# The last stage of a four-stage network: its residual and LayerNorm moved between engines, its steps reordered

**Profile.** The page is one execution under the profiler, slowest core; times in us unless marked ns, Lnnn a source line. Parts: engine busy times, 40 slices in busy tenths (PEclk is TensorE's granted clock), DMA queues, the critical chain, the costliest instruction groups (busy, mean ns, idle before and its releaser), DMA issues. The chain is left out here.

```text
span 2514.2 us, 57678 instructions
## 1 busy us (share of the span) xinstructions
PE 2240.3 (89%) x16717; PEld 1536.6 (61%) x16717; DVE 1934.7 (77%) x4478; ACT 1576.9 (63%) x4330; POOL 1187.2 (47%) x2155
## 2 busy tenths in 40 slices
PE   5999999999999999989899479999999999957666
PEld 3777777777777777766556345555555555535444
DVE  6778777787777777865555478888888888669997
ACT  6666666676666666654323258888887887724443
POOL 4444444444444444437511345565565555245665
PEclk9999999999999999999999789999999999978987
DMA  9100000000000000001122100000000000000000
GB/s 275 34 1 0 0 0 0 0 0 0 0 0 0 0 0 0 0 1 38 55 73 71 34 7 7 5 6 6 4 6 6 6 4 5 2 2 15 15 15 21
DMA packets 55754, 44.87 MB, mean 18 GB/s; under 512 B 6592, under 2 KB 48768, under 8 KB 55680
## 3 DMA queue, kind: packets, MB, share of 16 engines
q1 hardware_dynamic: 48176, 29.58, 4.1%
q0 software_dynamic: 6016, 13.64, 1.8%
q10 hardware_dynamic: 1488, 0.74, 0.1%
HBM read 24.02 MB, written 19.92 MB: 17 GB/s over the span
## 5 line engine op out<-in xcount | busy, mean ns | idle before, releaser
L493 POOL TENSOR_TENSOR a_probs<-a_probs,a_rden 128x256 f32<-128x256 f32 (+1 forms) x512 | 412.3, 826 | 610.1 <-DVE a_rden L580 610.1
L426 ACT ACTIVATE a_probs<-a_masked,a_nmax 128x128 f32<-128x128 f32 (+1 forms) x1024 | 451.7, 447 | 3.9 <-DVE a_nmax L574 0.9
L1677 DVE TENSOR_REDUCE q_nmax<-ps 128x2 f32<-128x512 f32 x512 | 346.2, 688 | 65.5 <-PE ps L1286 63.3
L569 DVE TENSOR_TENSOR a_masked<-ps,a_mask 128x768 f32<-128x768 f32 x256 | 245.2, 958 | 144.2 <-PE ps L287 142.5
L412 ACT ACTIVATE a_qkT<-ps 128x512 f32<-128x512 f32 x256 | 151.8, 593 | 312.7 <-PE ps L277 312.7
L1440 ACT ACTIVATE gate_up<-ps 128x512 f32<-128x512 f32 x512 | 297.2, 605 | 52.1 <-PE ps L1311 44.1
L574 DVE TENSOR_REDUCE a_nmax<-a_masked 128x2 f32<-128x256 f32 (+1 forms) x512 | 259.2, 548 | 8.9
L287 PE MATMUL ps<-a_qkT 64*128 64x128 f32 (+1 forms) x2048 | 237.1, 350 | 2.6 <-ACT a_qkT L412 0.5
L1286 PE MATMUL ps<-pool_a 128*128 128x256 bf16 x1024 | 199.7, 278 | 43.3 <-DVE q_nmax L1677 33.9
L297 PE MATMUL ps<-ident,a_probs 128*128 128x128 f32 x1536 | 209.7, 273 | 1.0 <-POOL a_probs L493 0.9
L297 PEld LDWEIGHTS ps<-ident,a_probs 128*128 128x128 f32 x1536 | 183.7, 141 | 27.4 <-POOL a_probs L493 2.0
(11 more groups left out here) (281 smaller groups left out, 4759.6 us busy)
## 6 DMA issues: line engine op xcount, KB each, us to landing
sorted_x<-pool_a SPq DMA_DIRECT2D x5, 1024.0 KB, 10.5
e_x<-sorted_x SPq DMA_DIRECT2D x80, 64.0 KB, 1.8
sorted_y<-e_y POOLq DMA_DIRECT2D x40, 128.0 KB, 2.2
x_all<-in_x SPq DMA_DIRECT2D x8, 512.0 KB, 7.4
gate_up<-in_gate_up SPq DMA_DIRECT2D x1, 4096.0 KB, 15.2
out<-f_o SPq DMA_DIRECT2D x32, 128.0 KB, 1.8
sorted_x<-b_rows,slot POOLq DMA_INDIRECT x64
sorted_x<-pool_a SPq DMA_DIRECT2D x16, 64.0 KB, 1.5
```

Of the source, the lines that this page charges most:

```text
L426: e = act.activation(probs[:, c % 2, g, part], masked[:, c % 2, g, part], ACT.Exp, bias=nmax[:, c % 2, w, g:g + 1], accum_out=den[:, c % 2 ...
L493: g.tensor_tensor(part, part, spread(rden[:, c % 2, w, :], (w + 1) * P), ALU.mult).then_inc(p_ok, 1)
L569: v.tensor_tensor(masked[:, c % 2], b_s[:, :, 0:COLS], across(row, 2), ALU.add).then_inc(masked_ok, 1)
L1677: v.tensor_reduce(nmax[:, :, h], b_rows[h % 2].rearrange("p (w t) -> p w t", w=WIN), AX.X, ALU.max, negate=True).then_inc(max_ok, 1)
```

**Starting point.**

- median of 3 runs: 2515.84 us (2515.22 to 2519.47)
- the profiled execution's own time: 2516.09 us
- span of its profile: 2514.2 us
- first and last start of the output's instructions (line 1859): 2255.8 and 2511.3 us
- busy in the whole span: PE 89%, DVE 77%, ACT 63%, POOL 47%

**Computes.**

```python
def fp4_quant_dequant(x):            # blocks of 16 along the last dim
    scale = jnp.max(jnp.abs(xb), axis=-1, keepdims=True) / 6.0
    scale = jnp.maximum(scale, jnp.float32(1e-12))
    xn = xb / scale
    idx = jnp.searchsorted(_MID, jnp.abs(xn))
    q = _GRID[idx] * jnp.sign(xn) * scale
...
def _L1_ffn_ref(x, w_gate, w_up, w_down):      # H, I = 128, 352
    gate = fp4_linear(x, w_gate)
    y = fp4_linear(x, w_up)
    h = jax.nn.silu(gate) * y
    return fp4_linear(h, w_down)
...
x = _layernorm(x + _L1_ffn_ref(x, ...), axis=-1)
```

**Modification.** The residual: before the down product, `narrow` starts each half of the PSUM bank with a product of the identity and x, so that the sum comes out of TensorE. VectorE's `finish` is gone. ScalarE copies the sum out of PSUM and sums the rows in the same instruction (`take_y`, `accum_out`), GpSimd makes minus the mean (`negate_mean`), ScalarE sums the squared deviations (`square_deviations`), and GpSimd's `deviation` is one operation shorter. The steps: VectorE finds the scales of x four steps ahead and rounds three ahead (three and two before); TensorE transposes x two steps ahead in a place of its own (`turn_x`); GpSimd scales h back at the head of the next step and divides h behind its work on x; ScalarE's order is new. The first and last steps of the pipeline are written out to match. The diff, without the declarations, the prologues and the loop bounds:

```diff
             @block.tensor
-                def widen(n):
+                def turn_x(n):
                     pe.wait_ge(x_ok, n + 1)
                     for j in range(2):
                         k = pe.transpose(b_xT[:, j * P:(j + 1) * P], x[:, j, :], m.ident[:])
                     k.then_inc(xT_ps, 1)
+
+                def widen(n):
                     pe.wait_ge(xT_ok, n + 1)
...
-                def narrow(n):
+                def turn_h(n):
                     pe.wait_ge(hq_ok, n + 1)
                     wait(pe, hT_ok, n)
...
+                def narrow(n):
+                    wait(pe, y_ok, n)
+                    for j in range(2):
+                        row = times(pe, n, 2) + j
+                        pe.matmul(b_y[:, j * D:(j + 1) * D], m.ident[:], m.x_all[:, bass.ds(row, 1), :], start=(j == 0), stop=False,
+                                  skip_group_check=True)
                     pe.wait_ge(hT_ok, n + 1)
-                    wait(pe, y_ok, n)
                     for j in range(2):
                         for c, (lo, hi) in cuts:
                             mm = pe.matmul(b_y[:, j * D:(j + 1) * D], hT[0:hi - lo, j, c * P:(c + 1) * P], m.ff_down[0:hi - lo, c, :],
-                                           start=(c == 0), stop=(c == 2))
+                                           start=False, stop=(c == 2), skip_group_check=True)
                     mm.then_inc(y_ps, 1)
 
                 def step(n, q):
                     if there(n, 1):
                         widen(n + 1)
                     if there(n, -1):
+                        turn_h(n - 1)
+                    if there(n, 2):
+                        turn_x(n + 2)
+                    if there(n, -1):
                         narrow(n - 1)
 
             @block.scalar
-                def activate(n, q):
+                def keep_xT(n):
                     act.wait_ge(xT_ps, n + 1)
                     act.activation(xT[:], b_xT[:, 0:2 * P], ACT.Copy).then_inc(xT_ok, 1)
+
+                def activate(n, q):
                     act.wait_ge(gu_ps, n + 1)
...
+                def take_y(n, q):
+                    act.wait_ge(y_ps, n + 1)
+                    for w in range(2):
+                        k = act.activation(s[:, q, w, :], b_y[:, w * D:(w + 1) * D], ACT.Identity, accum_out=row_sum[:, q, w:w + 1])
+                    k.then_inc(y_ok, 1)
+
+                def square_deviations(n, q):
+                    act.wait_ge(mean_ok, n + 1)
+                    for w in range(2):
+                        k = act.activation(off[:, w, :], s[:, q, w, :], ACT.Square, bias=less_mean[:, q, w:w + 1],
+                                           accum_out=square_sum[:, q, w:w + 1])
+                    k.then_inc(square_ok, 1)
...
                 def step(n, q):
+                    if there(n, -2):
+                        take_y(n - 2, q)
+                    if there(n, -3):
+                        layernorm_out(n - 3, 1 - q)
+                    if there(n, -2):
+                        square_deviations(n - 2, q)
+                    if there(n, 3):
+                        magnify_x(n + 3)
                     if there(n, 1):
                         activate(n + 1, 1 - q)
                     magnify_h(n)
                     if there(n, -1):
                         keep_h(n - 1)
-                    if there(n, 3):
-                        magnify_x(n + 3)
-                    if there(n, -3):
-                        layernorm_out(n - 3, 1 - q)
+                    if there(n, 2):
+                        keep_xT(n + 2)
 
             @block.gpsimd
-                def deviation(n):
-
-                    c = times(g, n, 3)
-                    g.wait_ge(var_ok, n + 1)
+                def negate_mean(n, q):
+                    g.wait_ge(y_ok, n + 1)
+                    g.tensor_tensor(less_mean[:, q, :], row_sum[:, q, :], by_d[:], ALU.mult).then_inc(mean_ok, 1)
+
+                def deviation(n, q):
+
+                    c = times(g, n, 2)
+                    g.wait_ge(square_ok, n + 1)
                     wait(g, o_ok, n)
-                    g.tensor_tensor(veps[:], mv[:, :, 1], m.ln_eps[:, 0:2], ALU.add).then_inc(chain_g, 1)
+                    g.sem_inc(gate_g, 1)
+                    g.tensor_scalar(veps[:], square_sum[:, q, :], 1.0 / D, LN_EPS, ALU.mult, ALU.add).then_inc(chain_g, 1)
                     g.wait_ge(chain_g, c + 1)
                     g.tensor_tensor(rs[:], veps[:], m.half2[:, 0:2], ALU.pow).then_inc(chain_g, 1)
                     g.wait_ge(chain_g, c + 2)
-                    g.tensor_tensor(bias[:], mv[:, :, 0], rs[:], ALU.mult).then_inc(chain_g, 1)
-                    g.wait_ge(chain_g, c + 3)
-                    g.tensor_tensor(bias[:], bias[:], m.minus[:], ALU.mult).then_inc(bias_ok, 1)
+                    g.tensor_tensor(bias[:], less_mean[:, q, :], rs[:], ALU.mult).then_inc(bias_ok, 1)
 
                 def step(n, q):
-                    divide_h(n, q)
+                    if there(n, -1):
+                        scale_h(n - 1, 1 - q)
+                    if there(n, -2):
+                        negate_mean(n - 2, q)
                     if there(n, 2):
                         scale_x(n + 2, q)
                     if there(n, 3):
                         divide_x(n + 3, 1 - q)
-                    scale_h(n, q)
+                    divide_h(n, q)
                     if there(n, -2):
-                        deviation(n - 2)
+                        deviation(n - 2, q)
 
             @block.vector
-                def finish(n, q):
...
                 def step(n, q):
                     multiply(n, q)
-                    if there(n, 2):
-                        round_x(n + 2)
+                    if there(n, 4):
+                        scales_x(n + 4, q)
                     if there(n, 3):
-                        scales_x(n + 3, 1 - q)
-                    if there(n, -2):
-                        finish(n - 2, q)
+                        round_x(n + 3)
                     round_h(n)
```

More of the change, by code:

```diff
@@ L1748, in fp4_feed_forward @@
         hT = sb("hT", [P, 2, 3 * P])
-        s, stats, mv = sb("s", [P, 2, 2, D]), sb("stats", [P, 2, 6]), sb("mv", [P, 2, 2])
+        s, off = sb("s", [P, 2, 2, D]), sb("off", [P, 2, D])
+        row_sum, square_sum, less_mean = sb("row_sum", [P, 2, 2]), sb("square_sum", [P, 2, 2]), sb("less_mean", [P, 2, 2])
+        by_d = sb("by_d", [P, 2])
         rs, bias = sb("rs", [P, 2]), sb("bias", [P, 2])
@@ L1755, in fp4_feed_forward @@
                              "grid_ok", "hq_ok", "hT_ps", "hT_ok", "y_ps", "y_ok"))
-        (chain_x, chain_h, stats_ok, gate_v, var_ok, chain_g, bias_ok, o_ok, xbig_ok, hbig_ok) = (
-            sem(w) for w in ("chain_x", "chain_h", "stats_ok", "gate_v", "var_ok", "chain_g", "bias_ok", "o_ok", "xbig_ok", "hbig_ok"))
+        (chain_x, chain_r, chain_h, mean_ok, square_ok, gate_g, chain_g, bias_ok, o_ok, xbig_ok, hbig_ok) = (
+            sem(w) for w in ("chain_x", "chain_r", "chain_h", "mean_ok", "square_ok", "gate_g", "chain_g", "bias_ok", "o_ok", "xbig_ok",
+                             "hbig_ok"))
         STEPS = SCALE_STEPS + GRID_STEPS
@@ L1767, in over_pairs @@
                 step(n, n % 2)
-            with eng.Fori(0, (N - 8) // 2) as i:
+            with eng.Fori(0, (N - 10) // 2) as i:
                 n = eng.snap(i * 2 + 5)
@@ L1771, in over_pairs @@
                 step(eng.snap(n + 1), 0)
-            for n in range(N - 3, N):
+            for n in range(N - 5, N):
                 step(n, n % 2)
@@ L1824, in step @@
                     if there(n, -1):
+                        turn_h(n - 1)
+                    if there(n, 2):
+                        turn_x(n + 2)
+                    if there(n, -1):
                         narrow(n - 1)
+                turn_x(0)
                 widen(0)
+                turn_x(1)
                 over_pairs(pe, step)
+                turn_h(N - 1)
                 narrow(N - 1)
@@ L1867, in step @@
                         keep_h(n - 1)
-                    if there(n, 3):
-                        magnify_x(n + 3)
-                    if there(n, -3):
-                        layernorm_out(n - 3, 1 - q)
+                    if there(n, 2):
+                        keep_xT(n + 2)
                 magnify_x(0)
                 magnify_x(1)
+                keep_xT(0)
                 activate(0, 0)
                 magnify_x(2)
+                keep_xT(1)
                 over_pairs(act, step)
+                take_y(N - 2, 0)
+                layernorm_out(N - 3, 1)
+                square_deviations(N - 2, 0)
                 keep_h(N - 1)
-                for n in range(N - 3, N):
-                    layernorm_out(n, n % 2)
+                take_y(N - 1, 1)
+                layernorm_out(N - 2, 0)
+                square_deviations(N - 1, 1)
+                layernorm_out(N - 1, 1)
             @block.gpsimd
@@ L1923, in step @@
```

(37 more changed lines are left out.)

**Outcome.** Run time went down by 0.99%.

| | before | after |
|---|---|---|
| median | 2517.65 us (2515.22 to 2520.62, 4 runs) | 2492.95 us (2490.97 to 2494.11, 4 runs) |
| ratio | | 0.9901, 95% interval 0.9883 to 0.9918 |
| span of the profile | 2514.2 us | 2491.9 us |
| first product with Silu (`multiply`) to the last | 2223.91 to 2493.76 us | 2226.74 to 2471.66 us |
| so a step, 31 of them | 8.70 us | 7.90 us |

The kernel is 24.7 us faster. In the two profiles the difference is 22.3 us, and all of it lies between the first and the last step: 31 x 0.80 = 24.9 us. The start of the stage's first step is 2.8 us later, and the tail behind the last step is 0.2 us shorter. Of the 2.8 us, 1.7 lie ahead of the stage, whose first instruction on VectorE starts at 2212.62 us before and at 2214.31 us after the change (earlier than the 2235 us named above).

A forecast was written before the change was run, and what follows sets the result against it. A loop through ScalarE and the down product was to bound the last stage: 7.7 us a step, 8.8 at the low clock, 8.0 mean. Gaining 31 x 0.74 = 23 us, less 3 us, gave 2496 us (2481 to 2513).

The forecast's parts named there:

- the work taken off VectorE: Last stage, VectorE: the add (0.421 us) and both row statistics (2 x 0.285 us) leave it, with two small aggregations.
- VectorE's new step: Last stage: VectorE's own work was to take near 7.1 us a step, where a step took about 8.74 us.
- the second rounding pass of x: VectorE, last stage: to lose part of its hold-up beside GpSimd's long products, at 1.001 us for 256 columns.
- a loop through ScalarE and the down product: Last stage: ScalarE's work, its wait for the down product and 0.3 us of handovers make 7.7 us a step.
- the squares: ScalarE, each step of the last stage: squaring the deviations adds at most about 2 x (0.481 + 0.193) us.
- ScalarE busy for 6.2 us a step: ScalarE, last stage: about 3.7 us a step now, plus the copy out of PSUM and the squares, makes 6.2 us.
- The copy out of PSUM with its row sums: ScalarE, each step of the last stage: the copy adds at most 2 x (0.384 + 0.193) us.
- The clock: Down product: 2.70 us at the low clock, 1.60 at the high; step 8.8 us for some 28% of the time.
- The products of the identity with x: TensorE, last stage: they run while it would wait for hT, and cost nothing.
- The longer head and tail: Start and end of the last stage's pipeline: they give 3 us of the gain back.

**Why the time came out near the prediction, and which steps of it failed.**

The prediction was 2496 us (2481 to 2513), with 8.0 us a step; measured were 2492.95 us and 7.90 us. That the work taken off VectorE brings the gain was right. That the number is so close is partly luck: two terms were wrong in opposite directions, and a third had the right size for another reason.

**The main cause: work left the engine that sets the pace.** The add of x, the row statistics and their aggregation occupied VectorE for 1.30 us a step in the kernel before, from the start of the add at 2406.00 to the rounding pass behind them at 2407.30 us:

```profile
2406.00 0.42 DVE L1967 TENSOR_TENSOR f_s<-x_all,ps 128x256 f32<-128x256 f32 x1
...
2407.13 0.25 DVE L1976 BATCH_NORM_AGGREGATE f_mv<-f_stats 128x2 f32<-128x6 f32 x2 [0.19 <-DVE f_stats L1971]
...
2407.30 0.85 DVE L128 SCALAR_TENSOR_TENSOR f_grid<-f_step_of,f_grid 128x704 f32<-128x704 f32 x1
```

VectorE was busy for 55 of 60 us, so nearly all of this counted. After the change VectorE's step is 0.80 us shorter, 25 us in 31 steps. With this work moved off VectorE but the old order of VectorE and GpSimd kept, the kernel took 2502.99 us against 2517.2 before. With the new order of all engines but this work put back on VectorE, it took 2524.9 us, 32 us more than the changed kernel and 0.3% more than the kernel before (ratio 1.0032, 1.002 to 1.0044).

**Where the rest of the 1.30 us went: more time held up behind GpSimd.** The prediction took VectorE's new step to be 7.1 us, as if the second rounding pass of x lost its hold-up (1.001 to 0.425 us, as it did) and nothing else gained one. Measured are 7.6 to 7.7 us at the high clock. A `tensor_scalar` on 128x16 values, which takes 0.176 us by itself, took 1.137 us, because it now falls on GpSimd's 1.39 us division of h and ends with it (2374.75 and 2374.72 us); two more on the scales of h went from 0.186 to 0.476 and 0.381 us. All hold-ups of a step were about 1.1 us before (0.58 + 0.48 + 0.04) and are 1.45 us now: 0.4 us given back. VectorE also waited more for ScalarE, 6.2 us in 20 steps against 1.5 us in 19, or 0.2 us a step. The two leave 0.7 of the 1.30 us, near the 0.80 measured. That the hold-up is a cost and not just a long record was shown by halving GpSimd's division: that product, the small operation and the step at the high clock all shrank by 0.6 us, and the kernel took 2469.69 us.

The Trainium skill, "SBUF — State Buffer", section "Who interferes with whom", says that VectorE and GpSimd share a port pair as a lock, that a `tensor_scalar` can take it, that an instruction with two SBUF inputs contends with a GpSimd instruction that reads SBUF, and that `tensor_reduce` never contends on this chip. The trace agrees: the reductions kept 0.41 and 0.886 us beside GpSimd's products, and in the kernel before the two-input second pass of x took 1.64 us where GpSimd's product had started ahead of it (2403.11 and 2403.09 us), and 0.42 us where it started first (2412.16 and 2412.23 us) and the product took 1.61 us instead of 1.38. So two VectorE operations with one input each fare differently here: the reduction runs beside the product, and the `tensor_scalar` behind it waits.

**The step that failed: ScalarE was not the new limit.** The prediction let a loop through ScalarE and the down product, 7.7 us at the high clock, set the pace above VectorE's 7.1. Taking the squares away, which cut ScalarE's busy time from 38.67 to 34.12 us in 60, left the time at 2492.63 us. The loop was sized too long by about 1.1 us. The prediction had ScalarE busy for 6.2 us a step; measured are 5.2 (39.17 of 60 us in the mean of two stretches, at 7.90 us a step). With the 1.4 us that it waited for the down product this makes 6.6 us, not 7.7. The copy out of PSUM with its row sums was put at 2 x (0.384 + 0.193) us and the squares at 2 x (0.481 + 0.193). In the step traced they took 0.62 us (2370.37 to 2370.99) and 0.88 us (2371.80 to 2372.68): each instruction was shorter than supposed (0.273 and 0.394 us), and the record of the read behind it overlaps its neighbours by about 0.1 us on either side, so that a sum of records is too long. VectorE was sized too short by 0.5 us. Two errors of opposite sign left the sum close: the step came out near 7.7 us for another engine's reason.

**The clock** cost about what was predicted, but at another place. The prediction put the lower clock on the down product (2.70 us instead of 1.60). After the change the down product took 1.60 us in the long steps too; the gate and up products took 4.2 to 4.3 us instead of 2.6 (5.0 in one step at the start). One long step, with the products, Silu, ScalarE's large copy, VectorE's rounding of h and the down product:

```profile
2378.62 4.33 PE L1807 MATMUL ps<-ff_gate_up,f_xT 128*128 128x352 f32 x8 [0.67 <-DVE f_h L2008]
...
2383.06 0.76 ACT L1858 ACTIVATE f_h<-ps 128x704 f32<-128x704 f32 x1 [1.69 <-PE ps L1807]
...
2383.71 0.78 ACT L122 ACTIVATE f_step_of<-f_grid 128x704 f32<-128x704 f32 x1
...
2384.53 0.89 DVE L128 SCALAR_TENSOR_TENSOR f_grid<-f_step_of,f_grid 128x704 f32<-128x704 f32 x1 [0.79 <-ACT f_step_of L122]
...
2385.30 1.60 PE L1828 MATMUL ps<-ff_down,f_hT 128*128 128x128 f32 x12 [1.03 <-ACT f_hT L1872]
```

Here VectorE waits 0.79 us for ScalarE, and another loop is the longest. VectorE's multiply (0.88 us), the products (4.33), Silu (0.76), the large copy (0.78) and two rounding passes (2 x 0.89) add up to 8.5 of the 8.58 us between two multiplies. With the products at 2.60 us the same sum is 6.8 us, less than VectorE's 7.6; this loop is read from the trace and was not tried by itself. The long steps took 8.4 to 8.6 us, one 9.3 us, where 8.8 was predicted; their excess is roughly 0.9 us, some 9 us in all. They were 10 of 31. The prediction had 28% from the granted clock before; after the change the granted clock of 0.91 and 0.94 means half speed for some 18 and 12% of the time (an estimate from the two levels, 1.2 and 2.4 GHz), but each fall met those products. So the agreement in size was luck.

**The products of the identity with x** cost nothing that the trace shows, as predicted: 0.61 us, run while TensorE would wait for hT; 1.0 to 1.5 us of idle time remain between them and the down product. They were not taken out by themselves.

**The longer head and tail** were predicted at 3 us and measured at 2.6 us, but 1.7 us of these lie ahead of the stage, in work that the change doesn't touch. The stage itself gave back 0.9 us.

**The new order** was weighed by the prediction only for the second rounding pass of x, and it helps only together with the move. With the work moved, the kernel took 2502.99 us in the old order of VectorE and GpSimd, and the new order takes off 10 us more. With the work on VectorE the new order adds 8 us (2517.2 to 2524.9 us). From the old order to the new the hold-ups go from 2.10 to 1.45 us a step with the work moved, and from about 1.1 to 1.5 us without.

**What to carry to other kernels.**

Before work is moved off a saturated engine, list the operations that GpSimd's products will lie beside afterwards: here the engine's step was its own work plus the hold-ups, and the hold-ups changed with every shift in order. A tiny operation whose record grows from 0.2 to 1.1 us is the sign; look for the GpSimd product that ends when it ends. Size the engine that receives the work by the time from first start to last end, not by a sum of records that overlap. Then take the added work away from that engine: if the time stays, the limit hasn't moved there.

**What was not expected of the hardware.**

The kernel with the old order and the moved statistics ran the middle of this stage at a granted clock of 1.00, with every gate and up product at 2.60 to 2.63 us. Its TensorE was no busier than after the change: 40.41 us in 60 against 45.37, of which some 3.4 us are two sets of those products running at the lower clock. After the change the clock fell in every third step; before one such fall TensorE had done the products with x, stood idle for 1.33 us, done the down product in 1.60 us and stood idle for 0.67 us. The order with the longer VectorE step, 8.3 against 7.65 us at the high clock, thus lost only 10 us, where 31 such steps would make 20: it paid nothing to the clock there. What decided between the two patterns wasn't tried and stays open.
